# Routed mixture-of-experts blocks: the transposes of the next block's rows placed directly behind those of z

## The chip, the cores and the metric

One Trainium2 chip, and of it one core. The metric is the device time of the whole program in microseconds (us), the median over runs. The profile shows one of its executions.

## The reference

1024 tokens (8 sequences of 128, width 512) go through two layers, and the result is added to the input. The second layer is what the change touches: 16 experts of inner width 256, of which each token uses 4, and one shared expert that all tokens use.

```
y      = x @ W.T + 2 * LoRA(x)                    # first layer, top 2 of 8 LoRA experts
scores = sigmoid(y @ gate_w.T) + bias             # top 4 of 16, weights normalised: cw[token, expert]
g, u   = y @ Wg[e].T, y @ Wu[e].T                 # for each expert e
out    = sum over e of (silu(g) * u * cw[:, e]) @ Wd[e].T
out   += (silu(y @ Sg.T) * (y @ Su.T)) @ Sd.T     # shared expert
result = x + out
```

## The kernel before, in words

The first layer and the routing come first, and then the shared expert over 8 tiles of 128 tokens. What follows is the routed part. All pairs (token, chosen expert) are sorted by expert and cut into blocks of 128 rows of one expert each, with padding rows where an expert's rows don't fill its last block. Here there are 38 blocks. The first 4 (`HEAD`) are written out, then come 8 turns of a group of 4 (`UNROLL`; on TensorE a real loop, `pe.Fori`; on ScalarE and VectorE one piece of code per group, reached by branches), and at the end half a group of 2.

A block b passes through five stages.

1. GpSimd gathers the 128 rows `xg` of y from DRAM (L1186). It issues the gather of block b+4 once the product of block b is done (`z_ready`).
2. TensorE transposes the rows in four 128x128 pieces into the bank `psT` (`turn_x`, L1006 to L1011; the rows of the trace show it as line L1010). ScalarE casts the bank to `x_hi` (L461, `high_x`), and VectorE takes the rest, `x_lo` (L793, `low_x`). A value is kept as a high and a low part, so that each product is made of three matmuls in the faster fp32r format: hi by hi (L922), hi by lo (L923), lo by hi (L924).
3. TensorE makes gate and up, 128x512, from `x_hi` and `x_lo` in 4 chunks (quarters) of the 512 contracted columns, three matmuls each (`gate_up`).
4. ScalarE makes silu of the gate half (L453), and VectorE multiplies it with the up half and the token's weight to give `z` (L803; in the trace the tile is named `acond` and silu is named `bcond`, whose memory they use).
5. TensorE transposes `z` in two 128x128 pieces into `psZ` (`turn_z`, L987), ScalarE casts it to `z_hi` (L457), VectorE takes `z_lo` (L788), and TensorE makes the down product in six matmuls (`down`). ScalarE copies that to `o_sb` (L467) and GpSimd adds it to the output rows in DRAM (L1203, for the last four blocks L1216).

Beside this ScalarE and VectorE split each newly loaded expert's weights in 6 pieces, `w_hi` (L430) and `w_lo` (L638), three or six of them in some steps, behind silu and behind the product.

The order on every engine is that of the code; each engine works its queue in order and waits on semaphores. TensorE works in steps. In `step` b it makes gate and up of block b, and between the chunks it does the transposes of `z` of block b-1 and of the rows of block b+1, and at the end the down product of block b-1. So at each step ScalarE finds in its queue `z_hi` of b-1, `x_hi` of b+1, silu of b, pieces of weights, `o_sb` of b-1; VectorE finds `z_lo` of b-1, `x_lo` of b+1, two loads from the table of blocks into registers (L852, L853), the product of b, pieces of weights.

The semaphores that bear on the change are: `gathered[buf]` (the rows have landed; `turn_x` waits for it), `t_done` (the rows are transposed; `x_hi` waits), `x_lo_ready` (the next step of TensorE waits for it at its beginning), `z_ready` (the product is made; `turn_z` waits, and GpSimd's gather), `zt_done`, `z_lo_ready` (`down` waits).

Of the kernel before, what the change touches and what calls it, by code (L numbers as in the profile page):

```python
# [24 lines left out]
DC = D // P  # L25
# [65 lines left out]
def build(nc, x_t, x_rows, lang, cond_w, cond_a, cond_b, gate_w, gate_bias, weights, consts, out):  # L91
    ctx = ExitStack()
    with ctx:
# [800 lines left out]
        def _(pe):  # L894
# [23 lines left out]
            def product(acc, hi, lo, wh, wl, chunks, of):  # L918


                for c in chunks:
                    mm(acc, hi(c), wh(c), start=(c == 0), stop=False)  # L922
                    mm(acc, hi(c), wl(c), start=False, stop=False)  # L923
                    last = mm(acc, lo(c), wh(c), start=False, stop=(c == of - 1))  # L924
                return last
# [58 lines left out]
            def turn_z(n, par):  # L984
                pe.wait_ge(z_ready, n + 1)
                for c in range(IC):
                    last = transpose(psZ[:, c * P:(c + 1) * P], z[:, par, c * P:(c + 1) * P], ident)  # L987
                last.then_inc(zt_done, 1)

            def part(w, at, first):  # L990

                return lambda c: w[:, bass.ds(at + (first + c) * D, D)]
# [14 lines left out]
            def turn_x(b, buf, par, turn):  # L1007
                pe.wait_ge(gathered[buf], 16 * (turn + 1))
                for c in range(DC):
                    last = transpose(psT[par][:, c * P:(c + 1) * P], xg[buf][:, c * P:(c + 1) * P], ident)  # L1010
                last.then_inc(t_done, 1)  # L1011
# [99 lines left out]
            def block_down(b, u, at):  # L1111
                if isinstance(b, int) and b < 0:
                    shared_down(TILES + b)
                    return
                down(TILES + b, u % 2, at)

            def step(b, u, next_turn, last_at, entry, at, carry=False):

                par = u % 2
                pe.wait_ge(x_lo_ready, b + 1)  # L1120
                pe.wait_ge(w_split, entry + 1)
                gate_up = lambda chunks: product(psGU[par][:], lambda c: x_hi[:, par, c], lambda c: x_lo[:, par, c],
                                                 part(w_hi, at, 0), part(w_lo, at, 0), chunks, DC)
                gate_up(range(0, 1))
                turn_z(b + (TILES - 1), 1 - par)
                gate_up(range(1, 2))
                turn_x(b + 1, (u + 1) % UNROLL, 1 - par, next_turn)
                gate_up(range(2, DC - 1))
                next_entry = pe.value_load(table[0:1, ENTRY, bass.ds(b + 1, 1)], min_val=1, max_val=E)
                gate_up(range(DC - 1, DC)).then_inc(gu_done, 1)  # L1130
                following = at, next_entry, pe.value_load(table[0:1, OFFSET, bass.ds(b + 1, 1)], min_val=0, max_val=LAST_OFFSET)
                if carry:
                    for reg, value in zip(carried, following):
                        pe.reg_mov(reg, value)
                block_down(b - 1, u - 1, last_at)
                return following
# [6 lines left out]
            for b in range(HEAD):  # L1143
                of_step = step(b, b, (b + 1) // UNROLL, *of_step, carry=(b == HEAD - 1))

            with pe.Fori(0, GROUPS + 1) as i:
                with pe.If(i < groups):
                    of_step = carried_values()
                    for u in range(UNROLL):
                        of_step = step(i.with_bounds(max_val=GROUPS - 1) * UNROLL + (HEAD + u), u, i + (HEAD + u + 1) // UNROLL,  # L1150
                                       *of_step, carry=(u == UNROLL - 1))
                with pe.If(i == groups):
                    with pe.If(half > 0):
                        first, of_step = groups.with_bounds(max_val=GROUPS - 1) * UNROLL + HEAD, carried_values()
                        for u in range(HALF_GROUP):
                            of_step = step(first + u, u, groups + (HEAD + u + 1) // UNROLL, *of_step,
                                           carry=(u == HALF_GROUP - 1))
                    last_block = groups * UNROLL + half * HALF_GROUP + (HEAD - 1)
                    turn_z(last_block + TILES, (HEAD - 1) % 2)
                    keep_busy(1)  # L1160
                    block_down(last_block, HEAD - 1, pe.snap(carried[0], min_val=0, max_val=LAST_OFFSET))
# [127 lines left out]
```

## Time and profile before

| | us |
|---|---|
| median of 3 runs | 309.54 |
| the three runs | 307.43, 309.54, 312.43 |
| the profiled execution, whole | 311.1 |
| its span, first to last instruction | 309.3 |
| TensorE busy in the span | 285.6 |
| VectorE, ScalarE, GpSimd busy | 158.4, 144.6, 123.3 |

The mean TensorE clock that was granted is 0.975 of the full 2.4 GHz. The profile page gives the busy time of each engine, the time line of the span, and the chain of work that ended last; the rows further down come from it and from the views of waits, of the time line and of stretches. The start of a matmul in these rows is measured and its end is modelled, so that the cost of one in a stream is read from start to start and not from its length.

### The profile page before, as it was taken

How to read it: one execution, taken by the hardware profiler on the slowest of the kernel's cores; microseconds unless marked ns; L12 is line 12 of the kernel's file. 1: busy time of each engine (PE TensorE's matmuls, PEld its weight loads, DVE VectorE, ACT ScalarE, POOL GpSimd, SP SyncE). 2: the span in 40 equal slices, each digit the busy share in tenths (PEclk: the TensorE clock that was granted, in tenths of full speed). 3: DMA queues.
4: the chain of work that ended last, by engine and by line, in shares of the span. 5: the costliest groups of instructions: out<-in, count | busy, mean ns of one | idle time of the engine just before them, and what ended most of it. 6: DMA issues, size and time to landing. Idle time of an engine off the chain costs nothing.

```text
span 309.3 us, 6049 instructions
## 1 busy us (share of the span) xinstructions
PE 285.6 (92%) x1422; PEld 227.7 (74%) x1423; DVE 158.4 (51%) x320; ACT 144.6 (47%) x296; POOL 123.3 (40%) x106
## 2 busy tenths in 40 slices
PE   6999999999949999799999999989999999999940
PEld 3987887767838777687888888868878788787620
DVE  1883554888634578553733642683555433232310
ACT  3716533413533667644734734773556533433410
POOL 0000000011995326465565546455465556454430
PEclk9999999999975999999999999999999999999996
DMA  7984111002758998999998698588665765656342
GB/s 245 408 340 170 68 70 69 1 8 37 273 170 150 323 266 262 248 242 282 276 237 255 99 279 172 81 259 159 124 104 105 119 112 114 107 105 107 42 62 34
DMA packets 17494, 50.88 MB, mean 165 GB/s; under 512 B 3536, under 2 KB 3536, under 8 KB 17424
## 3 DMA queue, kind: packets, MB, share of 16 engines
q0 software_dynamic: 9744, 22.61, 39.6%
q1 hardware_dynamic: 7136, 25.81, 23.2%
q10 hardware_dynamic: 576, 2.10, 1.8%
q14 instruction: 31, 0.25, 0.3%
q8 instruction: 7, 0.11, 0.1%
HBM read 35.75 MB, written 16.85 MB: 170 GB/s over the span
## 4 chain that ended last, share of the span: by engine, by line
PE 67%; DMA 10%; DVE 6%; POOL 5%; issue 4%; ACT 3%; DVEq 1%; SPq 1%; ACTq 0%; POOLq 0%
PE bank L922 19%; PE bank L924 18%; PE bank L923 18%; DMA raw<-weights 7%; PE bank L1010 4%; POOL lane_hot L1177 4%; PE bank L915 3%; PE bank L987 2%; DMA xT<-x_t 2%; PE bank L948 1%; DMA xg<-y_rows,row_i 1%; PE bank L1064 1%; ACT w_hi L430 1%; DVE z_lo L788 1%; DVE w_lo L638 1%
## 5 line engine op out<-in xcount | busy, mean ns | idle before, releaser
L1203 POOL DMA_INDIRECT out_rows<-o_sb,row_i x34 | 55.2, 1625 | 37.6 <-issue 21.2
L922 PE MATMUL bank<-w_hi,x_hi 128*128 (+1 forms) x152 | 66.7, 439 | 0.2 <-issue 0.2
L924 PE MATMUL bank<-w_hi,x_lo 128*128 (+1 forms) x152 | 60.0, 395 | 0.0
L923 PE MATMUL bank<-w_lo,x_hi 128*128 (+1 forms) x152 | 59.6, 392 | 0.0
L1186 POOL DMA_INDIRECT xg<-y_rows,row_i x39 | 40.4, 1036 | 43.1 <-DVE acond L803 38.5
L638 DVE TENSOR_TENSOR w_lo<-raw,w_hi (+1 forms) x72 | 45.6, 688 | 13.4 <-ACT w_hi L430 12.6
L430 ACT CAST w_hi<-raw (+1 forms) x72 | 39.8, 621 | 10.1 <-SPq L360 7.9
L467 ACT COPY o_sb<-bank 128x512 f32<-128x512 f32 x46 | 26.9, 584 | 35.2 <-PE bank L924 35.2
L922 PE MATMUL bank<-w_hi,z_hi 128*128 (+1 forms) x92 | 37.9, 412 | 4.5 <-DVE z_lo L788 4.4
L793 DVE TENSOR_TENSOR x_lo<-bank,x_hi 128x512 fp32r<-128x512 f32 x39 | 26.9, 689 | 23.3 <-ACT x_hi L461 23.1
L788 DVE TENSOR_TENSOR z_lo<-bank,z_hi 128x256 fp32r<-128x256 f32 x46 | 19.4, 421 | 37.6 <-ACT z_hi L457 36.1
L1168 POOL DMA_DIRECT2D out_rows<-o_sb x8 | 7.5, 1102 | 77.0 <-ACT o_sb L467 77.0
L923 PE MATMUL bank<-w_lo,z_hi 128*128 (+1 forms) x92 | 36.3, 394 | 0.0
L924 PE MATMUL bank<-w_hi,z_lo 128*128 (+1 forms) x92 | 36.2, 394 | 0.0
L453 ACT ACTIVATE bcond<-bank 128x256 f32<-128x256 f32 x46 | 17.7, 385 | 39.6 <-PE bank L924 39.5
L461 ACT CAST x_hi<-bank 128x512 fp32r<-128x512 f32 x39 | 22.9, 588 | 23.6 <-PE bank L1010 23.6
L924 PEld LDWEIGHTS bank<-w_hi,x_lo 128*128 128x128 f32 x152 | 28.5, 188 | 6.4
L803 DVE SCALAR_TENSOR_TENSOR acond<-bank,xg,bcond 128x256 f32<-128x256 f32 x38 | 18.4, 484 | 28.5 <-ACT bcond L453 22.9
L922 PEld LDWEIGHTS bank<-w_hi,x_hi 128*128 128x128 f32 x152 | 28.6, 188 | 5.8 <-issue 2.4
L923 PEld LDWEIGHTS bank<-w_lo,x_hi 128*128 128x128 f32 x152 | 28.9, 190 | 3.0
L922 PEld LDWEIGHTS bank<-w_hi,z_hi 128*128 128x128 f32 x92 | 17.5, 191 | 12.3 <-issue 6.6
L1010 PEld LDWEIGHTS bank<-cst,xg 128*128 128x128 f32 x156 | 19.4, 140 | 5.3
(157 smaller groups left out, 409.3 us busy)
## 6 DMA issues: line engine op xcount, KB each, us to landing
raw<-weights SPq DMA_DIRECT2D x24, 768.0 KB, 8.0
y_rows<-y_sb SPq DMA_DIRECT2D x8, 256.0 KB, 2.0
out_rows<-o_sb POOLq DMA_DIRECT2D x8, 256.0 KB, 6.1
xT<-x_t ACTq DMA_DIRECT2D x3, 512.0 KB, 7.8
xg<-y_rows,row_i POOLq DMA_INDIRECT x39, 4.0
out_rows<-o_sb,row_i POOLq DMA_INDIRECT x34, 5.1
xT<-x_t SPq DMA_DIRECT2D x1, 512.0 KB, 7.2
wcond<-cond_w SPq DMA_DIRECT2D x1, 512.0 KB, 9.3
```

Of the source, the lines that this page charges most:

```text
L430: nc.scalar.copy(w_hi[:, bass.ds(to + k * PIECE, PIECE)], raw[:, bass.ds(of + k * PIECE, PIECE)]).then_inc(w_hi_ready, 1)
L461: nc.scalar.copy(x_hi[:, par].rearrange("p c t -> p (c t)"), psT[par][:]).then_inc(x_hi_ready, 1)
L467: nc.scalar.copy(o_sb[:, buf], psO[par][:]).then_inc(o_ready, 1)
L638: last = tt(w_lo[:, bass.ds(to + k * PIECE, PIECE)], raw[:, bass.ds(of + k * PIECE, PIECE)], w_hi[:, bass.ds(to + k * PIECE, PIECE)].bitca ...
L788: tt(z_lo[:, par].rearrange("p c t -> p (c t)"), psZ[:, 0:INNER], z_hi[:, par].rearrange("p c t -> p (c t)").bitcast(F32), ALU.subtract).t ...
L793: tt(x_lo[:, par].rearrange("p c t -> p (c t)"), psT[par][:], x_hi[:, par].rearrange("p c t -> p (c t)").bitcast(F32), ALU.subtract).then_ ...
L922: mm(acc, hi(c), wh(c), start=(c == 0), stop=False)
L923: mm(acc, hi(c), wl(c), start=False, stop=False)
L924: last = mm(acc, lo(c), wh(c), start=False, stop=(c == of - 1))
L1010: last = transpose(psT[par][:, c * P:(c + 1) * P], xg[buf][:, c * P:(c + 1) * P], ident)
L1186: pool.indirect_dma_start(out=xg[b % 4][:], out_offset=None, in_=y_dram, in_offset=bass.IndirectOffsetOnAxis(ap=row_i[:, b:b + 1], axis=0) ...
L1203: pool.indirect_dma_start(out=out, out_offset=bass.IndirectOffsetOnAxis(ap=row_i[:, b:b + 1], axis=0), in_=o_sb[:, b % OUTS], in_offset=No ...
```

## The change

In `step`, the transposes of the next block's rows come directly behind those of `z`, after the first chunk of gate and up and not after the second. Nothing else differs: no instruction is added or removed, and the order of ScalarE, VectorE, GpSimd and of the DMA queue is as it was.

```
                 gate_up(range(0, 1))
                 turn_z(b + (TILES - 1), 1 - par)
-                gate_up(range(1, 2))
                 turn_x(b + 1, (u + 1) % UNROLL, 1 - par, next_turn)
-                gate_up(range(2, DC - 1))
+                gate_up(range(1, DC - 1))
                 next_entry = pe.value_load(...)
                 gate_up(range(DC - 1, DC)).then_inc(gu_done, 1)
```

TensorE, a step of the loop over groups, before (L922, L923, L924 are the three matmuls of a chunk, L987 the transposes of z, L1010 those of the rows, ISA and REGISTER_ALU the address work of its sequencer):

```order
L924 MATMUL bank<-w_hi,x_lo 128x512
L987 MATMUL bank<-cst,acond 128x128 [waits z_ready]
L987 MATMUL bank<-cst,acond 128x128
L922 ISA
L922 MATMUL bank<-w_hi,x_hi 128x512
L923 REGISTER_ALU
L923 MATMUL bank<-w_lo,x_hi 128x512
L924 MATMUL bank<-w_hi,x_lo 128x512
L1010 MATMUL bank<-cst,xg_72 128x128 [waits gathered0]
L1010 MATMUL bank<-cst,xg_72 128x128 x3
L922 ISA
```

The same step with the change:

```order
L924 MATMUL bank<-w_hi,x_lo 128x512
L987 MATMUL bank<-cst,acond 128x128 [waits z_ready]
L987 MATMUL bank<-cst,acond 128x128
L1010 MATMUL bank<-cst,xg_72 128x128 [waits gathered0]
L1010 MATMUL bank<-cst,xg_72 128x128 x3
L922 ISA
L922 MATMUL bank<-w_hi,x_hi 128x512
L923 REGISTER_ALU
L923 MATMUL bank<-w_lo,x_hi 128x512
L924 MATMUL bank<-w_hi,x_lo 128x512
L922 ISA
```

The wait for the gathered rows, with the four transposes behind it, has moved ahead of one chunk of three matmuls. The chunk still stands ahead of the next one.

VectorE, what stands between `x_lo` and the product in a step, in both kernels alike:

```order
L793 TENSOR_TENSOR x_lo<-bank,x_hi 128x512 [waits x_hi_ready]
L852 TENSOR_LOAD table
L852 ISA x2
L853 TENSOR_LOAD table
L853 ISA x2
L803 ISA [waits silu_ready]
```

Nothing has moved on VectorE. The two loads into registers and the product stand behind the wait of `x_lo`, which the transposes of the rows release through `x_hi`.

## Rows read from the trace of the kernel before

**Rows 1.** The page: busy us (share of the span) and instructions of each engine.
```profile
PE 285.6 (92%) x1422; PEld 227.7 (74%) x1423; DVE 158.4 (51%) x320; ACT 144.6 (47%) x296; POOL 123.3 (40%) x106
```

**Rows 2.** Stretches: length, busy of PE, PEld, DVE, ACT, POOL, then PEclk, DMA share, GB/s.
```profile
160.00:200.00 40.00, 40.00 (x200) 32.87 (x199) 18.75 (x35) 21.18 (x44) 20.57 (x17) 1.00 0.77 187
```

**Rows 3.** Time line of one step: start us, us, engine, line, operation [idle before <-releaser].
```profile
157.28 0.38 PE L987 MATMUL bank<-cst,acond 128*128 128x128 f32 x2
...
158.84 0.59 ACT L461 CAST x_hi<-bank 128x512 fp32r<-128x512 f32 x1 [0.76 <-PE bank L1010]
...
159.45 0.69 DVE L793 TENSOR_TENSOR x_lo<-bank,x_hi 128x512 fp32r<-128x512 f32 x1 [0.92 <-ACT x_hi L461]
...
159.80 0.39 PE L924 MATMUL bank<-w_hi,x_lo 128*128 x1
160.03 0.40 PE L922 MATMUL bank<-w_hi,z_hi 128*128 x1
...
160.84 0.49 DVE L803 SCALAR_TENSOR_TENSOR acond<-bank,xg,bcond 128x256 f32<-128x256 f32 x1 [0.69 <-ACT bcond L453]
...
161.41 0.39 PE L922 MATMUL bank<-w_hi,x_hi 128*128 x1
...
162.09 0.38 PE L987 MATMUL bank<-cst,acond 128*128 128x128 f32 x2
```

**Rows 4.** All waits: who waited for whom, us in total, times, longest.
```profile
PE bank L922 <- DVE z_lo L788: 4.4, 6, 1.7
```

**Rows 5.** Time line around TensorE's longest wait in the routed part.
```profile
127.07 1.67 ACT L430 CAST w_hi<-raw  x3 [2.40 <-SPq L360]
...
130.70 0.49 PE L922 MATMUL bank<-w_hi,z_hi 128*128 x1 [1.66 <-DVE z_lo L788]
```

**Rows 6.** Time line of the last step, up to the last transposes of z.
```profile
291.32 0.60 PE L1010 MATMUL bank<-cst,xg 128*128 128x128 f32 x4
...
292.57 0.69 DVE L793 TENSOR_TENSOR x_lo<-bank,x_hi 128x512 fp32r<-128x512 f32 x1 [0.92 <-ACT x_hi L461]
...
292.92 0.40 PE L924 MATMUL bank<-w_hi,x_lo 128*128 x1
...
293.35 0.39 ACT L453 ACTIVATE bcond<-bank 128x256 f32<-128x256 f32 x1 [0.81 <-PE bank L924]
...
294.31 0.40 PE L924 MATMUL bank<-w_hi,z_lo 128*128 x1
294.76 0.48 DVE L803 SCALAR_TENSOR_TENSOR acond<-bank,xg,bcond 128x256 f32<-128x256 f32 x1 [1.50 <-issue]
...
295.31 0.33 PE L987 MATMUL bank<-cst,acond 128*128 128x128 f32 x1 [0.59 <-DVE acond L803]
```

**Rows 7.** The chain that ended last: start us, us, what (DVEq is VectorE's sequencer).
```profile
282.24 0.31 DVEq L853
...
293.40 0.85 DVEq L853
...
298.51 0.59 ACT o_sb L467
```

**Rows 8.** GpSimd's last two additions: time line, 297 to 309.
```profile
299.89 1.54 POOL L1216 DMA_INDIRECT out_rows<-o_sb,add_col  x1 [2.14 <-ACT o_sb L467]
```

**Rows 9.** One gather (`xg`, 134 to 139): ns min/median/max, start; its landing; its transposes.
```profile
L1186 POOL DMA_INDIRECT xg<-y_rows,row_i x1: 980/980/980, 137.2 to 137.2; - x1
DMA to landing us min/median/max: 8.8/8.8/8.8
...
148.61 0.60 PE L1010 MATMUL bank<-cst,xg 128*128 128x128 f32 x4
```

**Rows 10.** Weight load of a row transpose, and dense short matmuls of 136 columns (stretch).
```profile
L1010 PEld LDWEIGHTS bank<-cst,xg x156: 138/140/143, 102.0 to 291.5; 128*128 128x128 f32 x156
L915 PEld LDWEIGHTS bank<-acond,xT x64: 190/190/337, 6.3 to 15.5; 128*128 128x128 f32 x64
13.00:15.00 2.00, 2.00 (x19) 2.00 (x19) 1.00 1.09 399
```

More of the change, by code:

```diff
@@ L1125, in step @@
                 turn_z(b + (TILES - 1), 1 - par)
-                gate_up(range(1, 2))
                 turn_x(b + 1, (u + 1) % UNROLL, 1 - par, next_turn)
-                gate_up(range(2, DC - 1))
+                gate_up(range(1, DC - 1))
                 next_entry = pe.value_load(table[0:1, ENTRY, bass.ds(b + 1, 1)], min_val=1, max_val=E)
```

## The prediction

> **What bounds the kernel now.** I read the page first. TensorE is busy for 285.6 of 309.3 us and no other engine is above 158.4 [rows 1], so only two things can move the time: what TensorE has to do, and the places where it waits. A stretch in the middle of the routed part shows the first kind: in 40 us TensorE is busy for all 40, at the full clock, while VectorE and ScalarE are busy for about half [rows 2]. There a wait that gets shorter on another engine gives nothing.
>
> The time line of one step shows how it is built [rows 3]. From one pair of z transposes to the next is 162.09 - 157.28 = 4.81 us. Six matmuls of the down product start within 161.41 - 160.03 = 1.38 us, so one of 512 columns costs 0.23. A step has 12 of them for gate and up and 6 for down, 18 x 0.23 = 4.14 us, and the six transposes have the remaining 0.67, or 0.11 each. That is also what the lengths say: four transposes last 0.60 and two last 0.38, hence 0.11 for each one more [rows 3, 6]. Two runs of transposes thus cost what their number makes them cost, and nothing more is seen for beginning or ending a run.
>
> The view of waits then tells where TensorE stands still. In total it is little: 4.4 us for `z_lo`, six times, the longest 1.7 [rows 4]. That longest one begins with a DMA of weights: ScalarE waited 2.40 us until the queue reported them, split them, VectorE followed, and `z_lo` stood behind those pieces [rows 5]. The other place is the last step, which the chain of waits names, and that one matters here [rows 6, 7].
>
> **The change, part by part.** Nothing is added or removed. Four transposes pass three matmuls, in each of the 38 steps.
>
> *TensorE's own work.* The same 24 instructions per step: 0. A bound on both sides comes from the same rows. The step is 4.81 us where 18 x 0.227 (the 0.23 at the low end of its rounding) + 0.66 would be 4.75. If all of that 0.06 were the price of two seams between transposes and long matmuls and one seam goes, the gain is 0.03 x 38 = 1.1 us. On the other side the weight load of a transpose lasts 140 ns while one transposes every 110 [rows 10]: if in a run of six no load could hide any more, each would cost 0.03 more, 0.18 per step, 38 x 0.18 = 6.8 us. I take 0, since it is nearest to a dense run that the trace has: 19 matmuls of 136 columns start in 2.00 us, 0.105 each, though their weight loads last 190 ns [rows 10].
>
> *x_hi and x_lo.* They begin 3 x 0.23 = 0.69 us sooner. In the step shown `x_lo` ends at 159.45 + 0.69 = 160.14, and the next step of TensorE, which waits for it, begins at 161.41 [rows 3]. The slack was 1.27 us and becomes 1.96. Worth 0. The moved cast would start at 158.84 - 0.69 = 158.15, behind `z_hi` in its queue as before, and the silu behind it needs the end of gate and up, which stays where it was. The cover of this zero is TensorE's own work; were it gone, at most 0.69 us per step could show.
>
> *The product.* It stands behind `x_lo` and two register loads on VectorE. In the middle of the run it starts at 160.84 after a wait for silu, 1.39 us behind the start of `x_lo`, and ends at 161.33, while the transposes that need it come at 162.09 [rows 3]. An earlier `x_lo` doesn't move it, since silu sets it. Worth 0.
>
> *The waits for z_lo.* `z_hi` and `z_lo` come from transposes that keep their place, and the waits arise behind pieces of weights [rows 5]. In such steps ScalarE and VectorE come late to the whole step, so `x_hi` follows `z_hi` at once and doesn't wait for TensorE: an earlier transpose finds nobody who would take it. The 4.4 us stay.
>
> *The gathers.* `turn_x` now asks 0.69 us sooner for rows. The tightest gather of the trace was issued at 137.2, took 8.8 us to land, so 146.0, and was transposed at 148.61 [rows 9]. Its slack goes from 2.6 to 1.9 us. Worth 0. When gathers are issued hangs on `z_ready`, which isn't moved, and no DMA moves in any queue.
>
> *The last step.* Here the moved transposes are on the path. They start at 291.32, and `x_lo` behind them, through `x_hi`, at 292.57 [rows 6]. Then VectorE's sequencer loads its two values; the second load lasts 0.85 us, where it lasted 0.31 in an earlier step [rows 7]. The product starts only at 294.76, 2.19 behind the start of `x_lo`, though its silu was ready at 293.35 + 0.39 = 293.74 [rows 6]. TensorE ended its down product (last start 294.31, free at 294.54) and got `z` only at 295.31: 0.77 us lost. With the change `x_lo` starts at 292.57 - 0.69 = 291.88 and the product at 291.88 + 2.19 = 294.07. Silu would allow it about 1.04 behind the last matmul of gate and up (in the middle 160.84 - 159.80), that is at 292.92 + 1.04 = 293.96, so the loads still decide, just. `z` is transposed at 295.31 - 0.69 = 294.62. All that follows hangs on it in one chain: `z_hi`, `z_lo`, the last down product, `o_sb`, the last addition to the output [rows 7]. GpSimd had been idle for 2.14 us when `o_sb` came [rows 8], so it is ready 0.69 sooner too. Gain 0.69 us. The bounds are 0, if the slow load ends at a fixed moment whatever stands ahead of it, and 0.77, all that TensorE waits there.
>
> **Sum.** 0 + 0 + 0 + 0 - 0.7 us. Span 309.3 - 0.7 = 308.6, whole execution 311.1 - 0.7 = 310.4. The profiled execution was 1.6 us above the median of the runs; against the median it is 309.54 - 0.7 = **308.8 us**.
>
> **The rivals.**
>
> *Nothing moves at all.* The slow load in the last step is a matter of the moment, not of the order: in an execution where it takes 0.31 as elsewhere, the product would have started at 292.57 + 2.19 - 0.54 = 294.22, and TensorE would have waited only some 0.2 us. Or it ends at a fixed time. Then the change is worth 0 to 0.2: 309.5 us. For it: one row alone is the evidence. Against: the idle time before that product is 1.50 us with no engine to blame, and the code there is entered by a branch just before.
>
> *Fewer seams.* Joining two runs saves 0.03 us a step as bounded above, besides the last step: 309.54 - 0.7 - 1.1 = 307.7 us. Against it stands that two transposes and four transposes both come out at 0.11 each.
>
> *Slower: the run of six is bound by weight loads.* The place is between the fourth and the sixth transpose of each step; the price is 0.03 us for each that costs its load's 140 ns and not 110, at the most 0.18 a step; it decides as soon as the six take more than 0.67 us, and from 0.04 us on it eats the gain of the last step. At its full price: 309.54 - 0.7 + 6.8 = 315.6 us. Against it: the 19 starts in 2 us [rows 10]. The trace has the row transposes in fours only, at 0.11 each. The Trainium skill (TensorE: Matmul & The Clock Gate, Part 2, on dispatch) has a rule that is of the same kind with another place: the sequencer's microcode spends about 62 ns on a matmul, and this becomes the bound when the array's work is shorter. An estimate by it, if the weight load of a transpose costs the sequencer as much again, is 124 ns for a transpose, 14 more than the rows have, or 6 x 0.014 x 38 = 3.2 us in all.
>
> *A smaller price of the same mechanism.* If only the last two of the six lose their cover, the price is 2 x 0.03 x 38 = 2.3 us: 309.54 - 0.7 + 2.3 = 311.1 us.
>
> *A gather comes late.* It decides when a gather takes over 8.8 + 1.9 = 10.7 us, which none did. Each such one costs its excess, perhaps 1 us, and gives back nothing: 309.8 us.
>
> **How the numbers follow.** The forecast as worked out: 0.58, at 308.8. Nothing moves: 0.22, at 309.5. Fewer seams: 0.08, at 307.7. The smaller price: 0.05, at 311.1. The full price: 0.03, at 315.6. A late gather: 0.04, at 309.8. The runs of the kernel before lie between 307.43 and 312.43, so that a median of three can itself be off by 2 us or so. With this the range is 306.7 to 311.2; it leaves out the full price and the outer runs. A difference of about 2%, 6.2 us here, is what a measurement of this kernel can tell from no change. Slower by more than that takes the full price nearly: 0.03. Faster by more than that has no mechanism in the rows; 0.02 for one I don't see. Within 2%: 0.95.
>
> **What would show it.** In the profile after, six transposes stand in a row at 0.11 us a piece and the step in the middle is still 4.8 us; were it 4.9 or more, the weight loads are the bound, and at 4.77 the seams were. `x_hi` comes 0.45 behind `z_hi` and not 1.1. `x_lo` ends 1.9 us ahead of the next step. TensorE's wait for `z_lo` is still 4 to 5 us in all. In the last step the wait for the product at L987 is gone or under 0.2 us, with `x_lo` starting 0.7 us nearer to `z_lo`. TensorE never waits for `xg`. The prediction is wrong if the step has another length, if new waits for the gathers appear, or if the waits for `z_lo` change by more than 1 us.

## The result, and the profile after

| | before | with the change |
|---|---|---|
| median, us (20 runs each) | 308.62 | 306.08 |
| lowest to highest | 307.40 to 312.43 | 304.52 to 307.92 |
| ratio, 95% interval | | 0.992 (0.9896 to 0.9943) |
| profiled execution, us (span) | 311.1 (309.3) | 305.29 (303.5) |

The change makes the kernel 2.5 us faster, 0.8%, with the interval at 1.8 to 3.2 us. By the bound of 2% this counts as the same. The forecast was 308.8 us with a range of 306.7 to 311.2, so the direction was right and the time lies below the range.

The page of the changed kernel, busy time of each engine, answers to [rows 1]:

```profile
PE 281.6 (93%) x1422; PEld 227.6 (75%) x1423; DVE 157.6 (52%) x320; ACT 144.2 (48%) x296; POOL 123.0 (41%) x106
```

The counts are the same. VectorE and ScalarE lose under 1 us of work, TensorE is busy for 4.0 us less with the same instructions. The ends of matmuls are modelled, so the 4.0 is rough, but it says that the gain is not only in waits: the same stream runs in less time.

The time line of one step after the change, in a stretch where TensorE never waits, answers to [rows 3] (start us, us, engine, line, operation):

```profile
181.81 0.38 PE L987 MATMUL bank<-cst,acond 128*128 128x128 f32 x2
182.02 0.60 PE L1010 MATMUL bank<-cst,xg 128*128 128x128 f32 x4
182.22 0.37 ACT L457 CAST z_hi<-bank 128x256 fp32r<-128x256 f32 x1 [0.31 <-PE bank L987]
182.38 0.48 PE L922 MATMUL bank<-w_hi,x_hi 128*128 x1
...
182.66 0.59 ACT L461 CAST x_hi<-bank 128x512 fp32r<-128x512 f32 x1
...
183.28 0.69 DVE L793 TENSOR_TENSOR x_lo<-bank,x_hi 128x512 fp32r<-128x512 f32 x1 [0.23 <-ACT x_hi L461]
...
185.25 0.48 DVE L803 SCALAR_TENSOR_TENSOR acond<-bank,xg,bcond 128x256 f32<-128x256 f32 x1 [1.28 <-ACT bcond L453]
...
185.88 0.39 PE L922 MATMUL bank<-w_hi,x_hi 128*128 x1
...
186.56 0.38 PE L987 MATMUL bank<-cst,acond 128*128 128x128 f32 x2
```

The reader is to see three things. The six transposes follow each other (181.81, 182.02) and the first long matmul starts at 182.38, 0.57 us behind the first of them, so a transpose still costs 0.11 at most. `x_hi` follows `z_hi` by 0.44 us, where it was 1.1 apart, and `x_lo` ends at 183.97, 1.9 us ahead of the next step at 185.88. And the step is 186.56 - 181.81 = 4.75 us, not 4.81.

One step is read to 0.01 us, too coarse for this. The mean of many steps between two waits is read to 0.001. Before, 11 steps:

```profile
147.70 0.27 PE L987 MATMUL bank<-cst,acond 128*128 128x128 f32 x1
...
200.48 0.38 PE L987 MATMUL bank<-cst,acond 128*128 128x128 f32 x2
```

With the change, 10 steps:

```profile
148.50 0.27 PE L987 MATMUL bank<-cst,acond 128*128 128x128 f32 x1
...
196.07 0.38 PE L987 MATMUL bank<-cst,acond 128*128 128x128 f32 x2
```

That is 52.78 / 11 = 4.798 and 47.57 / 10 = 4.757 us. This length, the **quiet step**, is what the experiments below compare. Over 38 steps the difference of 0.041 is 1.6 us, if the steps that are disturbed by waits gain as much, which isn't shown. It is a mean: to the nanosecond, nine of the ten steps of the change take 4.753 or 4.754 us and one 4.787, and those of before take from 4.787 to 4.807.

The last step answers to [rows 6]:

```profile
286.58 0.69 DVE L793 TENSOR_TENSOR x_lo<-bank,x_hi 128x512 fp32r<-128x512 f32 x1 [0.23 <-ACT x_hi L461]
...
288.57 0.48 DVE L803 SCALAR_TENSOR_TENSOR acond<-bank,xg,bcond 128x256 f32<-128x256 f32 x1 [1.30 <-ACT bcond L453]
...
288.98 0.39 PE L924 MATMUL bank<-w_hi,z_lo 128*128 x1
289.21 0.38 PE L987 MATMUL bank<-cst,acond 128*128 128x128 f32 x2
```

TensorE goes from its last down matmul to the transposes of `z` in 0.23 us, without the wait of 0.59 [rows 6]. The product now waits for silu, and `z` is in time.

The waits of TensorE for `z_lo` answer to [rows 4]:

```profile
PE bank L922 <- DVE z_lo L788: 2.9, 5, 1.0
```

They are 1.5 us less, by which the prediction calls itself wrong ("by more than 1 us"), and the profiled execution as a whole is 5.8 us shorter, more than twice the difference of the medians. One pair of profiles thus mixes the change with what differs from execution to execution; the second profiles below sort that out.

### The profile page after: what moved, and what is told of

It is laid out like the page before. It is cut to its first block, busy times and chain, and to the rows that moved or that the text cites. A ratio compares the mean times of both kernels' runs of the same rounds, so it can differ in the third digit from the quotient of the medians.

```text
span 303.5 us, 6049 instructions
## 1 busy us (share of the span) xinstructions
PE 281.6 (93%) x1422; PEld 227.6 (75%) x1423; DVE 157.6 (52%) x320; ACT 144.2 (48%) x296; POOL 123.0 (41%) x106
## 4 chain that ended last, share of the span: by engine, by line
PE 74%; DVE 9%; POOL 5%; DMA 3%; ACT 3%; issue 3%; DVEq 0%; ACTq 0%; SPq 0%; POOLq 0%
PE bank L922 22%; PE bank L924 21%; PE bank L923 20%; PE bank L1010 5%; POOL lane_hot L1176 4%; DMA wcond<-cond_w 3%; PE bank L987 3%; PE bank L948 1%; PE bank L1064 1%; DVE w_lo L638 1%; DVE z_lo L788 1%; ACT w_hi L430 1%; POOL out_rows L1215 1%; DVE acond L784 0%; ACT o_sb L467 0%
## 5 line engine op out<-in xcount | busy, mean ns | idle before, releaser
L922 PE MATMUL bank<-w_hi,x_hi 128*128 (+1 forms) x152 | 63.1, 415 | 0.1
L924 PE MATMUL bank<-w_hi,x_lo 128*128 (+1 forms) x152 | 59.5, 391 | 0.0
L923 PE MATMUL bank<-w_lo,x_hi 128*128 (+1 forms) x152 | 59.4, 391 | 0.0
L922 PE MATMUL bank<-w_hi,z_hi 128*128 (+1 forms) x92 | 37.6, 408 | 2.9 <-DVE z_lo L788 2.9
L924 PE MATMUL bank<-w_hi,z_lo 128*128 (+1 forms) x92 | 36.2, 393 | 0.0
L923 PE MATMUL bank<-w_lo,z_hi 128*128 (+1 forms) x92 | 36.1, 392 | 0.0
L922 PEld LDWEIGHTS bank<-w_hi,x_hi 128*128 128x128 f32 x152 | 28.6, 188 | 6.7 <-issue 1.8
L924 PEld LDWEIGHTS bank<-w_hi,x_lo 128*128 128x128 f32 x152 | 28.5, 188 | 6.1
L923 PEld LDWEIGHTS bank<-w_lo,x_hi 128*128 128x128 f32 x152 | 28.7, 189 | 4.5
L922 PEld LDWEIGHTS bank<-w_hi,z_hi 128*128 128x128 f32 x92 | 17.5, 190 | 10.0 <-issue 5.0
L1010 PE MATMUL bank<-cst,xg 128*128 128x128 f32 x156 | 23.4, 272 | 0.0
```

## The experiments

Three theories were put up for the shorter step. **S**: it is the break itself. A second run of transposes in the stream of long matmuls costs something, and joining the runs saves it. **X** (in a narrower form **C**): the rows come sooner, so that ScalarE's and VectorE's casts leave TensorE's way. **W** and **P**, formed later: it is the wait in the middle of the stream, or the small lead of TensorE's sequencer over the array. All ratios are against runs of the kernel before on the same chip.

| kernel | runs of transposes in a step | quiet step, us (steps counted) | ratio to before (95%) |
|---|---|---|---|
| before | 2, three matmuls between | 4.798 (11) | |
| before again | same | 4.798 (11) | 0.9957 (0.992 to 0.9993) |
| change | 1 | 4.757 (10) | 0.992 (0.9896 to 0.9943) |
| change again | 1 | 4.756 (10) | 0.9924 (0.9888 to 0.996) |
| joined, one chunk later | 1 | 4.753 (8) | 0.9921 (0.9892 to 0.995) |
| one matmul between | 2 | 4.781 (10) | 0.9958 (0.9925 to 0.9992) |
| three runs | 3, one and two between | 4.792 (10) | 0.9994 (0.9963 to 1.0024) |
| six matmuls between | 2 | 4.83 to 4.84 (3 and 3) | 1.0228 (1.0184 to 1.0272) |
| before, without casts | 2 | 4.798 (11) | 0.9952 (0.9915 to 0.9989) |
| change, without casts | 1 | 4.756 (10) | 0.9926 (0.9886 to 0.9966) |
| before, wait moved ahead | 2 | 4.798 (10) | 1.0001 (0.9967 to 1.0035) |
| before, a load less | 2 | 4.800 (10) | 0.9987 (0.9963 to 1.001) |
| change, a load less | 1 | 4.755 (11) | 0.9907 (0.9878 to 0.9935) |

The kernel before against itself came out at 0.9957, with an interval that just misses 1. Ratios of single kernels in this table are thus good to about half a per cent. The four ratios of kernels with the joined run behind the first chunk and no load more, and that of the run joined one chunk later, lie from 0.9907 to 0.9926, so the gain itself repeats. The verdicts below rest on the quiet step, which repeats to 0.002 us.

### Joined, one chunk later

```
-                gate_up(range(0, 1))
+                gate_up(range(0, 2))
                 turn_z(b + (TILES - 1), 1 - par)
-                gate_up(range(1, 2))
                 turn_x(b + 1, (u + 1) % UNROLL, 1 - par, next_turn)
                 gate_up(range(2, DC - 1))
```

> Both runs of transposes joined as in the change, but behind the second chunk of gate and up: the rows are transposed where they were before, z is transposed 0.69 us later. Theory S (seams: each return from transposes to long matmuls costs 0.045 us, and the change saves one a step): the quiet step is 4.755 us as after the change, not 4.80, and the time is 1.7 us below before (306.9 against 308.6). Theory X (x_hi and x_lo begin 0.69 us sooner, which takes them off TensorE's way): the quiet step stays at 4.80 us and the time at 308.6, or more where z_lo comes later. In both the last step still waits 0.6 to 0.8 us for the product.

Eight steps of it, from the time line:

```profile
243.95 0.38 PE L987 MATMUL bank<-cst,acond 128*128 128x128 f32 x2
...
281.97 0.38 PE L987 MATMUL bank<-cst,acond 128*128 128x128 f32 x2
```

38.02 / 8 = 4.753 us. The rows are transposed where they were before, and the step is that of the change. Theory X falls, and S holds so far. The time, 306.62 us as the median of 12 runs against 308.82, is below what S gave, by an amount inside the interval. The profiled execution was a long one, 312.68 us, with 6.5 us of waits for `z_lo` and 0.4 us for a gather; the eight steps lie between such waits. Its last step still waited 0.4 us for the product, less than the 0.6 to 0.8 expected.

### One matmul between, and three runs

```
                 turn_z(b + (TILES - 1), 1 - par)
-                gate_up(range(1, 2))
+                mm(psGU[par][:], x_hi[:, par, 1], part(w_hi, at, 0)(1), ...)
                 turn_x(b + 1, (u + 1) % UNROLL, 1 - par, next_turn)
+                mm(psGU[par][:], x_hi[:, par, 1], part(w_lo, at, 0)(1), ...)
+                mm(psGU[par][:], x_lo[:, par, 1], part(w_hi, at, 0)(1), ...)
```

> One single matmul of the second chunk stands between the z transposes and the row transposes: the rows are transposed 0.46 us sooner than before, with two seams as before. Theory S: the quiet step is 4.80 us, and only the last step gives something (up to 0.46 us): 308.2 against 308.6. Theory X: the quiet step falls to two thirds of the way, about 4.77, and the time by 1.2 us plus the last step's 0.46: 306.9.

```profile
150.43 0.38 PE L987 MATMUL bank<-cst,acond 128*128 128x128 f32 x2
...
198.24 0.38 PE L987 MATMUL bank<-cst,acond 128*128 128x128 f32 x2
```

47.81 / 10 = 4.781 us, between the two expectations. S in the form "a fixed 0.045 for each break" is wrong here: a break with one matmul in it costs 0.024, little more than half of the 0.041 of one with three.

The second kernel puts the last two row transposes behind those two matmuls (`turn_x` takes a range of pieces).

> The row transposes are cut in two pairs, one matmul behind the z transposes and two matmuls later: three runs of transposes a step, x complete where it was before. Theory S: one more seam, the quiet step is 4.845 us and the time 1.7 us above before (310.3). Theory X: 4.80 us and 308.6.

```profile
148.99 0.38 PE L987 MATMUL bank<-cst,acond 128*128 128x128 f32 x2
...
196.91 0.38 PE L987 MATMUL bank<-cst,acond 128*128 128x128 f32 x2
```

47.92 / 10 = 4.792 us, and the time is that of before. The 4.845 of S was not there either. So the number of breaks alone does not set the cost.

The recorded starts are in nanoseconds (the time line prints hundredths of a us), and they show where the time is. The first matmul behind any run of transposes starts the next one 313 to 319 ns later. Elsewhere in the middle of a stretch they stand 227 apart. In the step of the change shown above (181.81) the gaps that follow are 233 and 231, and then 227. In the step of before shown in [rows 3] they are 235 and 229 behind the first run, and behind the second 235, 233, 236, 224, 231, 236, 228, 232 and 231 before they are 227 again. Other steps of before have only the end of that train behind the second run (230, 236, 229, 232, 231), and these are the steps of 4.79 to 4.80 us. So long matmuls stand some ns too far apart for a while behind a run, in the joined order for two of them and in the order of before for two and then five to nine.

This train of gaps does not need a second run. It follows the single run of some steps below (joined at the beginning of the step, no row transposes), and the one step of 4.787 us of the change (167.51) has it (231, 230, 231, 236, 228, 233, 231) in the middle of its long matmuls, behind no transpose at all. What decides between the short train and the long one, these runs don't show.

### The change again, and the kernel before again

> The change itself once more, for a second profile of it beside a second measurement. All theories: quiet step 4.755 us, time 2.5 us below before. If the waits for z_lo in the first blocks (0.74, 0.36 us in the first profile of the change; 0.74, 0.31, 0.50, 1.83 before) come from the change, they are small here too; if they hang on when the weights land in that execution, they differ from the first profile.

> The kernel before once more, for a second profile. If the waits for z_lo in the first blocks belong to the order, they are again about 2.6 us in all between 102 and 135 us; if to the moment at which weights land, they lie anywhere from 0.6 to 5 us, as in the profiles of the other kernels. The quiet step is 4.800 us, and TensorE waits 0.4 to 0.6 us for the last product.

The quiet steps repeat: 4.756 (151.35 to 198.91, 10 steps) and 4.798 us (147.36 to 200.14, 11 steps). The waits for `z_lo` between 102 and 135 us, the first blocks, don't. In the second profile of before:

```profile
PE bank L922 <- DVE z_lo L788: 2.5, 2, 2.0
```

and in the second profile of the change:

```profile
PE bank L922 <- DVE z_lo L788: 2.0, 2, 1.4
```

In the first profiles they were 2.6 and 0.8 us, in the kernel joined one chunk later 4.7, and in the one with three runs 0.6. Both orders have small and large ones. The 1.8 us that the first pair of profiles shows in the change's favour there can therefore not be put down to the change: the second pair shows 0.5. The last product was waited for 0.4 us in the second profile of before, and not at all in the second of the change.

### The casts left out, in both orders

These two kernels leave out the casts of the rows for all blocks but the first two, so that the products use old rows.

```
             def high_x(b, par):
                 act.wait_ge(t_done, b + 1)
+                if not (isinstance(b, int) and b < 2):
+                    act.sem_inc(x_hi_ready, 1)
+                    return
```

and the same in `low_x`.

> The order of before, with the casts x_hi and x_lo of blocks 2 and on left out (their semaphores are counted up at once), so that ScalarE and VectorE read no bank of row transposes; the transposes themselves stay. The products of those blocks use old rows. Theory C (the 0.042 us a step are matmuls slowed by 3 to 8 ns each while ScalarE and VectorE take x_hi and x_lo from the bank): the quiet step falls from 4.800 to about 4.75 us. Theory S (they belong to the break that a second run of transposes makes in the stream of long matmuls): it stays at 4.80.

> The same casts left out in the order of the change. Theory C: the quiet step is that of the first of these two kernels within 0.01 us, 4.74 to 4.75. Theory S: it stays near 4.757 us and is 0.04 below the first of the two.

Before without the casts, 11 steps:

```profile
145.38 0.38 PE L993 MATMUL bank<-cst,acond 128*128 128x128 f32 x2
...
198.16 0.38 PE L993 MATMUL bank<-cst,acond 128*128 128x128 f32 x2
```

The change without them, 10 steps:

```profile
148.17 0.38 PE L993 MATMUL bank<-cst,acond 128*128 128x128 f32 x2
...
195.73 0.38 PE L993 MATMUL bank<-cst,acond 128*128 128x128 f32 x2
```

52.78 / 11 = 4.798 and 47.56 / 10 = 4.756 us: each order keeps its step to 0.001 us though ScalarE and VectorE have 1.3 us less to do in it. Theory C falls. The 0.042 belongs to TensorE's own stream.

### The change in the last two steps alone

```
-                gate_up(range(1, 2))
+                if not joined:
+                    gate_up(range(1, 2))
                 turn_x(b + 1, (u + 1) % UNROLL, 1 - par, next_turn)
-                gate_up(range(2, DC - 1))
+                gate_up(range(1 if joined else 2, DC - 1))
```

with `joined` true in the two steps of the half group.

> The change in the last two steps alone. Both theories for the quiet step: 4.800 us. The forecast's step: TensorE's wait for the product before the last transposes (0.59 us before, 0.4 and 0.4 in the two kernels that kept the rows' place) is gone, and the time is 0.5 to 0.8 us below before, 308.1.

The ratio was 0.9979 (0.9942 to 1.0017) and the median 308.73 us against 309.13: no gain that can be told from none, and none of the expected size excluded. Its quiet step is 4.799 (149.64 to 197.63, 10 steps). The wait for the last product is gone:

```profile
292.63 0.40 PE L924 MATMUL bank<-w_hi,z_lo 128*128 x1
292.86 0.38 PE L987 MATMUL bank<-cst,acond 128*128 128x128 f32 x2
```

The transposes of `z` start 0.23 us behind the last down matmul. (One wait of 0.2 us for a product is left, a step earlier, at 288.68.) Before had 0.6 and 0.4 in its two profiles, so the term is worth 0.4 to 0.6 us by the traces.

### Six matmuls between

```
                 turn_z(b + (TILES - 1), 1 - par)
-                gate_up(range(1, 2))
+                gate_up(range(1, DC - 1))
                 turn_x(b + 1, (u + 1) % UNROLL, 1 - par, next_turn)
-                gate_up(range(2, DC - 1))
```

> The row transposes one chunk later than before: six long matmuls between the two runs of transposes, where the quiet step is 4.757 us with none, 4.778 with one, 4.800 with three. Theory S1 (a second run costs a fixed 0.04 once a few long matmuls stand between): 4.80 us. Theory S2 (the cost grows with the number between, 0.007 to 0.02 each): 4.82 to 4.85. Theory L (it is the lateness of the rows that costs, x_hi and x_lo reaching further into the step): above 4.80 as well, and waits for x_lo appear; with the casts left out this has already failed, so I expect no such waits beyond 0.2 us a step.

This was 7.0 us slower (1.0228), more than 38 steps of 4.82 to 4.85 us give, and for another reason. All waits of the kernel have it:

```profile
DVE acond L803 <- issue: 28.9, 36, 1.6
...
PEld bank L987 <- DVE acond L803: 9.9, 25, 1.7
...
PE bank L987 <- DVE acond L803: 2.9, 4, 1.3
```

Before it was 5.6 us in 7 times for the first and 1.4 us in 2 times for the second, in which the weight load of a transpose waits for the product. One step of it:

```profile
187.15 0.69 DVE L793 TENSOR_TENSOR x_lo<-bank,x_hi 128x512 fp32r<-128x512 f32 x1 [1.62 <-ACT x_hi L461]
...
188.57 0.48 DVE L803 SCALAR_TENSOR_TENSOR acond<-bank,xg,bcond 128x256 f32<-128x256 f32 x1 [0.72 <-issue]
...
189.10 0.44 PE L987 MATMUL bank<-cst,acond 128*128 128x128 f32 x2
```

The product now starts 1.42 us behind the start of `x_lo`, held by the two register loads between them and no longer by silu. It ends at 189.05, 0.05 us ahead of the transposes. Whatever stands behind it on VectorE is late too. This is the forecast's mechanism of the last step, spread over all of them, and it says where the slack lies: one chunk later than before it is used up. Only six nearly quiet steps were left to count, at 4.83 and 4.84 us, and the product comes so close to the transposes in them that the pure cost of this break stays uncertain.

### No row transposes

```
-                gate_up(range(1, 2))
-                turn_x(b + 1, (u + 1) % UNROLL, 1 - par, next_turn)
+                pe.wait_ge(gathered[(u + 1) % UNROLL], 16 * (next_turn + 1))
+                gate_up(range(1, 2)).then_inc(t_done, 1)
```

> The order of before without the row transposes of blocks 2 and on (their wait and their signal stay, and the casts read the old bank). One run of transposes of z a step is left. Theory S: the quiet step is 4.800 less 4 transposes of 0.109 and less the 0.042 of the second run, 4.32 us. If the 0.042 belongs to something else in the step, it is 4.36 us.

The kernel leaves out the row transposes of all blocks but the first ones, and its products use old rows. (In the first step they stay, which the cut above doesn't show.) Its time was 0.9668 of before, 299.08 us. In a step this short ScalarE and VectorE fall behind, and TensorE waits 5.9 us for `z_lo` and has hardly two undisturbed steps in a row. The shortest steps are 4.32 to 4.33 us, as S gives, but others with no wait in them take up to 4.36, with the long train of gaps behind their only run of transposes (135.65: 235, 233, 236, 224, 231, 236, 228, 234, 232, 231). So this decides nothing between the two expectations, and it shows that one run a step can cost as much as two.

### All transposes apart

Each of the six is followed by one of the matmuls of the second and third chunk.

> All six transposes of a step apart, one long matmul between each: six runs a step. Theory S, 0.021 for each run more with one matmul between: 4.757 + 5 x 0.021 = 4.86 us. If only the second run costs and further ones share its price: 4.79 (three runs with one and two matmuls between had 4.793).

The undisturbed steps are 4.80 to 4.83 us, between the two expectations, and the time was 1.0142 (1.0076 to 1.0208) of before. Six runs with one matmul between cost from nothing to 0.03 us more than two runs with three, at most 1.1 us over 38 steps, and the kernel lost 4.4. The rest must be in the disturbed steps. The rows are complete 0.46 us later than before here; whether that is the reason was not tested.

### Joined at the beginning of the step

> Both runs joined at the very beginning of the step, ahead of the first chunk. Theory S: the stream alone is 4.757 us a step. But the product of the block before ends at 161.33 in the step shown of before, 0.08 us ahead of the place where the transposes would now start, so that TensorE may wait up to 0.1 us a step for it: 4.76 to 4.86 us. Time: 306.5 if there is no such wait, 310 if there is.

The quiet steps vary from 4.75 to 4.82 us and the ratio is 0.9985 (0.9954 to 1.0015). In part `z` comes at the last moment, as was expected: the weight loads of its transposes waited 6.9 us in 30 times for the product. But a step in which nothing waits isn't always short either:

```profile
177.17 0.39 PE L924 MATMUL bank<-w_hi,z_lo 128*128 x1
177.40 0.38 PE L987 MATMUL bank<-cst,acond 128*128 128x128 f32 x2
...
181.94 0.39 PE L924 MATMUL bank<-w_hi,z_lo 128*128 x1
182.17 0.38 PE L987 MATMUL bank<-cst,acond 128*128 128x128 f32 x2
```

The transposes follow the last down matmul by the usual 0.23 us at both ends, and the step is 4.77 us, where another of the same profile (158.32 to 163.07) is 4.75. Behind its one run the gaps are 225, 230, 236, 229, 232 and 231 ns. Joining alone is not enough.

### The wait moved ahead

```
                 gate_up(range(0, 1))
+                pe.wait_ge(gathered[(u + 1) % UNROLL], 16 * (next_turn + 1))
                 turn_z(b + (TILES - 1), 1 - par)
```

and `turn_x` without it, in the order of before.

> The order of before, with the wait for the gathered rows moved ahead of the z transposes, so that the second run of transposes has no wait of its own in the middle of the stream. Theory W (the 0.042 is the price of a wait that stands between long matmuls, since an instruction with a wait is not issued ahead): the quiet step falls to 4.757 us. Theory S (it is the price of breaking the long matmuls a second time): it stays at 4.800.

```profile
151.41 0.38 PE L987 MATMUL bank<-cst,acond 128*128 128x128 f32 x2
...
199.39 0.38 PE L987 MATMUL bank<-cst,acond 128*128 128x128 f32 x2
```

47.98 / 10 = 4.798 us. Theory W falls, for the wait for the rows.

### Two loads more, one load less

```
                 turn_x(b + 1, (u + 1) % UNROLL, 1 - par, next_turn)
+                for k in range(2):
+                    pe.value_load(table[0:1, ENTRY, bass.ds(b + 1, 1)], min_val=1, max_val=E)
```

> The change, with two more loads from the table into registers of TensorE's sequencer behind the joined run, values that nobody uses. Theory P (long matmuls run 3 to 7 ns apart too slowly when the sequencer is only a little ahead of the array, and the order of before takes that lead away): the quiet step rises from 4.757 to 4.80 or more. Theory S: it stays at 4.757 to 4.765.

The kernel took 326.99 us, 1.0607 of before, 18 to 21 us more than the others. TensorE waited for its own sequencer, as its first row of waits says:

```profile
PE bank L922 <- issue: 7.2, 20, 0.6
```

So the lead is small in this kernel, and a load from the table is dear. Two of them in 38 steps cost 20.9 us against the change (306.08), 0.27 us a load. But a step that wasn't starved was 4.75 us (175.21 to 179.96), so this doesn't decide between the theories. The next two kernels go the other way.

```
-                following = at, next_entry, pe.value_load(table[0:1, OFFSET, bass.ds(b + 1, 1)], ...)
+                following = at, next_entry, pe.snap((next_entry & (PLACES - 1)) * WROW, ...)
```

> The order of before, with the second load from the table in each step (the place of the weights) worked out from the first value by two register operations. TensorE's sequencer has less to do; its array has the same. Theory P (the sequencer's small lead makes the long matmuls stand 3 to 7 ns too far apart): the quiet step falls from 4.800 towards 4.757 us, and the time by up to 1.6 us. Theory S: 4.800 us and no change in time.

> The change, with the same load less. Theory P: the quiet step falls a little below 4.757, to 4.74, and the time by up to 0.6 us against the change. Theory S: 4.757 us, the time of the change (0.992 of before). Either way it is a candidate for the fastest of these kernels.

In the order of before, 10 steps:

```profile
148.87 0.38 PE L987 MATMUL bank<-cst,acond 128*128 128x128 f32 x2
...
196.87 0.38 PE L987 MATMUL bank<-cst,acond 128*128 128x128 f32 x2
```

48.00 / 10 = 4.800 us. In the order of the change, 11 steps:

```profile
144.63 0.38 PE L987 MATMUL bank<-cst,acond 128*128 128x128 f32 x2
...
196.93 0.38 PE L987 MATMUL bank<-cst,acond 128*128 128x128 f32 x2
```

52.30 / 11 = 4.755 us. Neither step moved by more than 0.002. Theory P falls as far as one load is concerned: it changes neither order's step, where up to 0.04 was expected. The last kernel has the lowest ratio of all, 0.9907 (0.9878 to 0.9935), but it can't be told from the change's 0.992.

## Why the prediction was wrong

**What bounds the kernel** held. TensorE's stream and its few waits were the two places from which all of the gain came.

**TensorE's own work, taken as 0**: this is the step that failed. The text read from [rows 3] that transposes cost 0.11 each, in twos as in fours, and "nothing more is seen for beginning or ending a run". It had the remainder in its hand: 4.81 against 18 x 0.227 and six transposes, 0.06 us too much. The sum of 4.14 and 0.67 hid it, since the 0.23 was read from six down matmuls (1.38 us) that stand too far apart themselves: six at 0.227 would be 1.36. Where it bounded the seams it gave half of the 0.06 to each. Measured, the joined order keeps little of it (4.757 in place of 4.75), and the order of before had 0.041 more, about two thirds of the 0.06. The mechanism stood among the rivals as "fewer seams", at 0.03 a step, 1.1 us and a chance of 0.08. Its size was 1.6 us and it was the larger term. "Seams" is only half of the mechanism, though: what costs is the train of wide gaps behind a run, and its length isn't fixed.

**x_hi, x_lo and the product** held: `x_lo` ends 1.9 us ahead of the next step, silu still sets the product, and leaving the casts out moved no quiet step. The kernel with six matmuls between confirms the slack from the other side.

**The waits for z_lo** can't be judged as closely as they were forecast. The range given for them in the profile (4 to 5 us in all) missed, at 2.9 us in the first profile, but the second had 4.2, and before had 4.4 and 4.1. They differ by 1.3 us between executions of one order, and a share of the change in them isn't shown.

**The gathers** held. TensorE never waited for `xg`.

**The last step** held in its mechanism: the wait is gone in both profiles of the change. Its size, 0.69, came from one profile, in which the slow load took 0.85 us; in the second it took 0.65, and the waits in the two were 0.6 and 0.4 us. So the term is 0.4 to 0.6 us.

**The slower rivals** did not come. A run of six transposes goes at 0.11 each. The estimate of 0.124 by the Trainium skill (TensorE: Matmul & The Clock Gate, Part 2, on dispatch) didn't come either; the page states its 62 ns for a sequencer with hardware decode off, a condition that the prediction left out and that no run here shows. The sequencer is nearer to its limit than the array's rows tell, as the two more loads showed, but the change doesn't add to it.

**The sum** is then 1.6 us for 38 steps and 0.4 to 0.6 for the last, 2.0 to 2.2, against a measured 2.5 (1.8 to 3.2). The median that the forecast started from, 309.54 of three runs, was 0.9 above that of 20 runs. With 308.62 even the unchanged forecast would have said 307.9.

What stays open is why long matmuls stand some ns further apart for a while behind a run of transposes, and what makes that while long in the order of before and short in the change. The casts, the wait for the rows in the stream and one of the sequencer's loads are excluded by the runs above.

## What to carry to other kernels

Where TensorE is never idle, count the step over ten or more repetitions and to the nanosecond before calling a reordering free: a remainder of 1% of a step was most of the result here. Try short fp32 transposes together in one run between long matmuls, and count the step again: it paid in two of the three places tried. Place the run so that neither its producer nor its consumer comes onto the path. With the run at the beginning of the step, next to the product that it needs, the gain was gone; with the row transposes one chunk later than before, `x_lo` and what is queued behind it came late and the kernel lost 7.0 us.

## What the runs showed of the hardware

- Behind a run of 128x128 transposes the long fp32r matmuls (512 columns) start 224 to 240 ns apart, in the mean about 232, for two to nine of them, and then 227. In the mean of ten steps of 18 such matmuls, a second run cost 0.041 us with three of them between, and 0.024 with one. The train of wide gaps can be as long behind a single run.
- TensorE's sequencer has little to spare in a loop with addresses from registers. Two further loads from SBUF into registers cost about 0.27 us each in a step (20.9 us in 38 steps), while one load less gave nothing.
- Two, four and six transposes in a row take 0.13, 0.35 and 0.57 us to the start of the next matmul, 0.11 for each further one. The granted clock stayed at the full 2.4 GHz in the stretch from 160 to 200 us with these runs in it, as it was before [rows 2]:

```profile
160.00:200.00 40.00, 39.01 (x197) 32.36 (x195) 21.34 (x40) 23.41 (x50) 20.33 (x17) 1.00 0.76 174
```
